# Where the pass-1 units stand between the score matmuls of an attention step

## What was changed

The ring entries of a step move from places 1 and 4 to places 0 and 3: a pass-1 unit is issued after the first score matmul of each pair and no longer after the second. Entries of the output projection and the small entries of VectorE and GpSimd that are scheduled in the same table move along; their order among themselves stays. No instruction is added or removed.

```diff
-UNIT_AT = (1, 4)
+UNIT_AT = (0, 3)
```

## What the kernel has to compute

```python
x = L0_attn_x                                # (4, 1024, 256) f32
xn = _layernorm(x, axis=-1)
# attention: 16 query heads, 2 key/value groups, head size 16
q = q * cos + rotate_half(q) * sin;  q = q * hd ** (-0.5)
k = k * cos + rotate_half(k) * sin
scores = jnp.einsum('bqhd,bkhd->bhqk', q, k_exp) * hd ** (-0.5)
attn = jax.nn.softmax(scores, axis=-1)
out = jnp.einsum('bhqk,bkhd->bqhd', attn, v_exp).reshape(b, s, d)
attention = out @ wo + bo
# feed-forward: silu gate, Walsh-Hadamard transform of the hidden layer
hidden = fwht(jax.nn.silu(xn @ W1.T) * (xn @ W3.T))
x = x + attention + hidden @ W2.T
```

## The kernel as it stood

| what | before |
|---|---|
| median of 3 executions | 1044.83 us (1043.95 to 1045.26) |
| the profiled execution, its own time | 1045.26 us |
| its span | 1043.4 us |
| mean granted clock of TensorE | 0.974 |
| TensorE busy (matmuls) | 961.8 us, 92% of the span |
| VectorE busy | 862.1 us, 83% |
| ScalarE busy | 669.6 us, 64% |
| GpSimd busy | 91.9 us, 9% |

### Profiler output for the unedited kernel

How to read it: one execution, slowest core, us unless ns; L and a number is a source line. 1 busy time by engine, 2 the same in 40 slices (tenths; PEclk the granted TensorE clock), 3 DMA queues, 4 the chain that set the end, 5 groups by cost and what they waited for, 6 DMA issues and landing times.

```text
span 1043.4 us, 20454 instructions
## 1 busy us (share of the span) xinstructions
PE 961.8 (92%) x8180; PEld 469.1 (45%) x8180; DVE 862.1 (83%) x1172; ACT 669.6 (64%) x1244; POOL 91.9 (9%) x157
## 2 busy tenths in 40 slices
PE   3789999999999959999999999999999999999993
PEld 3568879878888822222222222222222222222222
DVE  4976585685775689999999999999999999999921
ACT  3132241231322306998898898898898898898891
POOL 3410010110110000000000000000000000000000
PEclk9899999999999967999999999999999999999997
DMA  6010110101100211121121121121121221221101
GB/s 183 21 51 1 51 51 1 52 14 38 51 1 31 64 35 37 30 59 47 33 61 38 43 60 47 34 59 46 34 61 44 76 62 40 78 62 39 58 22 51
DMA packets 52240, 48.60 MB, mean 47 GB/s; under 512 B 21168, under 2 KB 37808, under 8 KB 52144
## 3 DMA queue, kind: packets, MB, share of 16 engines
q1 hardware_dynamic: 47280, 45.46, 15.7%
q10 hardware_dynamic: 4864, 1.84, 0.7%
HBM read 31.78 MB, written 11.01 MB: 41 GB/s over the span
## 4 chain that ended last, share of the span: by engine, by line
PE 46%; DVE 43%; ACT 4%; issue 4%; ACTq 1%; DMA 1%; SPq 0%; POOLq 0%; DVEq 0%
DVE negmax L889 29%; PE ps L950 17%; PE ps L1099 13%; PE ps L1082 7%; PE ps L1052 5%; DVE hid_p L793 4%; PE ps L1058 3%; DVE work L787 3%; ACT work L687 2%; ACT work L634 1%; ACT osum L675 1%; DVE stats L702 1%; DVE work L740 1%; ACTq L600 1%; DVE xn L714 1%
## 5 line engine op out<-in xcount | busy, mean ns | idle before, releaser
L687 ACT ACTIVATE work<-ps 128x512 f32<-128x512 f32 x1024 | 555.7, 597 | 95.6 <-PE ps L1082 81.7
L889 DVE TENSOR_REDUCE negmax<-ps 128x2 f32<-128x1024 f32 x512 | 585.8, 1211 | 2.7 <-PE ps L1052 1.7
L1099 PE MATMUL ps<-work,v 128*32 128x256 f32 x4096 | 328.1, 392 | 11.6 <-ACT osum L675 10.6
L1052 PE MATMUL ps<-k,w2h 48*128 48x512 f16 x1024 | 203.4, 391 | 15.6 <-DVE negmax L889 12.8
L1082 PE MATMUL ps<-q,k 50*128 50x512 f16 x1024 | 205.7, 389 | 0.2
L950 PE MATMUL ps<-xnt_p,w_p 128*128 128x512 f32 x768 | 192.0, 404 | 9.2 <-DVE work L787 5.2
L634 ACT ACTIVATE work<-ps 128x512 f32<-128x512 f32 x64 | 38.3, 598 | 226.6 <-PE ps L950 137.2
L1099 PEld LDWEIGHTS ps<-work,v 128*32 128x32 f32 x4096 | 81.2, 108 | 193.5 <-issue 113.1
L950 PEld LDWEIGHTS ps<-xnt_p,w_p 128*128 128x128 f32 x768 | 144.0, 192 | 41.7 <-DVE work L787 8.0
L1082 PEld LDWEIGHTS ps<-q,k 50*128 50x128 f16 x1024 | 51.0, 93 | 214.9 <-ACT work L687 185.9
L950 PE MATMUL ps<-w2t_p,hid_p 128*128 128x256 f32 x768 | 90.5, 279 | 2.6 <-DVE hid_p L793 2.0
(11 more groups left out here) (72 smaller groups left out, 419.7 us busy)
## 6 DMA issues: line engine op xcount, KB each, us to landing
qk_parts<-qkp SPq DMA_DIRECT2D x16, 384.0 KB, 2.9
w2h<-qk_parts SPq DMA_DIRECT2D x96, 64.0 KB, 2.8
k<-qk_parts SPq DMA_DIRECT2D x192, 32.0 KB, 1.9
q<-qk_parts SPq DMA_DIRECT2D x96, 64.0 KB, 2.3
x_in<-in_x SPq DMA_DIRECT2D x8, 512.0 KB, 3.5
x_in<-osum SPq DMA_DIRECT2D x128, 32.0 KB, 2.0
xn<-recip_rows SPq DMA_DIRECT2D x32, 128.0 KB
out<-y SPq DMA_DIRECT2D x3, 1024.0 KB, 6.0
```

Of the source, the lines that this page charges most:

```text
L687: nc.scalar.activation(prob[j % 2][:, h, :], ps[:, 4 + u % 3, :], ACT.Exp, scale=scale_reg).then_inc(exp_done, 1)
L889: nc.vector.tensor_reduce(negmax[m % 2][:, half, :, j, t % (ST // QB)], two, AX.X, ALU.max, negate=True).then_inc(ring_free, 1)
L1052: m = pe.matmul(two[:, e, :], q1[p][rows, j, t * P:(t + 1) * P], k1[p][rows, half * 512:(half + 1) * 512], start=True, stop=True)
L1099: m = pe.matmul(ps[VW * h:VW * (h + 1), 7, cols], v2[p][:, kt, :], prob[s % 2][:, h, cols], start=(kt == 0 and c == 0), stop=(kt == ST - 1 ...
```

## Expected

TensorE was to bound the loop: 1.34 to 1.37 us a half plus 0.05 for the output projection, about 1.40 against 1.205; 488 x 0.195 = 95 us more, thus 1140 us, range 1115 to 1160 us.

## Measured

New time over old: 1.0073, so slower.

The kernel after takes 1052.63 us (median, 1051.46 to 1053.09) against 1045.05 us (1043.95 to 1045.52) for the kernel before on the same chip: ratio 1.0073, 95% interval 1.0055 to 1.0090. It is slower, as forecast, but by 7.6 us and not by 95 us. The profiled execution after took 1049.41 us, its span is 1047.6 us, its mean clock 0.971.

What follows compares the result with a forecast made beforehand.

Steps and rivals of the forecast that it cites:

- 95 us: Attention loop: 512 halves less 24 units done before it leave 488 x 0.195 us more, thus 1140 us.
- the direction: Whole kernel: slower 0.94, within 0.2% 0.04, faster 0.02.
- issued in order, that is three slots where there were two: TensorE, each half with the unit between its scores: one slot more, 0.21 to 0.24 us.
- reading of the pairs: Pass-2 scores: the two of a pair, in different row halves, run side by side, x2 in 0.39 us; a unit's two also.
- the strongest way to the other side: Lone score still overlaps the neighbouring unit, or TensorE's distances hide slack: VectorE stays the bound, about 1039 us; faster had 0.02.
- The price of a slot: TensorE in a half: one slot more is 0.21 to 0.24 us, the score-to-unit distance.
- What bounds the loop: Attention loop: TensorE about 1.40 us a half after, against 1.205; VectorE (1.13) and ScalarE (1.12) then wait.
- The 1.13 us that the prediction took as TensorE's own: TensorE's half before: score pair to unit 0.24, unit to value group 0.32, value group to next pair 0.57 us.
- the projection (4.5 us in 100): Output projection on TensorE, 600 to 700 us: 4.5 us / 83 = 0.05 us added to each half.

## Afterwards

### Why the prediction had the direction right and the size wrong

**The main cause.** The kernel after is 0.73% slower (1052.63 against 1045.05 us) because 28 of the loop's 512 half steps (two scores, in 488 of them a pass-1 unit of two matmuls, and a value group) hold an output projection, whose full-height matmuls now stand between the two score matmuls. Each score then runs alone in its slot (0.22 us, the distance between two starts in one row half), and those halves grow from 2.274 to 2.487 us: 28 x 0.213 = 6.0 of the 6.8 us that the loop grew by. With those 28 halves alone put back as before, and the unit between the scores in the other 460 that hold one, the kernel took 1046.98 us against 1046.13 us, ratio 1.0013 (1.0003 to 1.0023). With the projection alone moved between the scores, and no unit, it took 1049.45 us against 1044.62 us, ratio 1.0049.

**The step that failed: "issued in order, that is three slots where there were two".** With the unit between the scores the issue order is upper-half score, upper-half unit matmul, lower-half unit matmul, lower-half score (upper and lower half of the array's rows). The prediction took this as the order of starts, and charged one slot more, 0.21 us or more of TensorE's time, to all 488 halves that hold a unit: 95 us net, where the kernel took 7.6 us more. In the trace of the kernel after, the unit's lower-half matmul starts at 600.185 us beside the upper-half score, 0.22 us ahead of the upper-half unit matmul that was issued before it, and that one starts at 600.404 us beside the lower-half score. It does so, by over 0.1 us, in 435 of the 460 halves with a unit alone between the scores; in the other 25 the unit started 0.15 us or more behind the first score. The four matmuls fill two slots in either order, and a half takes 1.113 us against 1.109. The Trainium skill, "TensorE: Matmul & The Clock Gate", section "Part 3: Packing small matmuls", says that matmuls start and end in program order. For the starts this trace shows otherwise, and the measurement decides. For the ends it fits, as far as semaphores show them: the first score's landed at 600.578 us, the unit's at 600.804 and the second score's at 600.838, in the order of issue. The unit's landed 0.02 us behind the recorded end of the later unit matmul, although the one that carries it had started 0.22 us earlier.

**What made the failed step plausible.** Its reading of the pairs was right: two matmuls in different row halves run side by side. In the kernel before the two scores of a pair start at 520.554 and 520.558 us. The same section of the Trainium skill says so for different row groups, and this trace agrees, with 0.004 us between the starts. But this shows which matmuls may overlap, not that the engine waits to start one behind a blocked one in the other half. The prediction named the overlap of a lone score with the neighbouring unit as the strongest way to the other side, with 1039 us, and left 0.06 for all outcomes that are not slower. That overlap is what the traces show, but the gain that it was to bring did not come either.

**The direction was luck.** The cost that was to make the kernel slower, a slot in each of 488 halves, was not there. What made it slower, the projection between the scores in 28 halves, the prediction did not look at.

**The price of a slot was right.** With both scores of a pair in one row half (one execution, 1221.28 us, of which about 90 us go with a lower clock in its first two iterations), three matmuls stand in that half, and a half takes 1.321 us against 1.109: 0.212 us, where the prediction had 0.21 to 0.24. That kernel's iteration of 64 halves grew by 10.85 us at the full clock. So TensorE has no slack to hide a slot, and had the new order cost one in all 488 halves, the loop would have grown by about 10.85 / 64 x 488 = 83 us (an estimate from that run), where the prediction had 95.

**What bounds the loop was right in substance.** TensorE and VectorE are within 2% of each other: 1.109 us a half where TensorE sets the pace, 1.131 us where VectorE does. The 1.13 us that the prediction took as TensorE's own came from a stretch that VectorE paced (and its lines give 0.23 us from score to unit and 1.12 in sum, which changes little). The shares of the chain that ended last are no measure of the change: they jump from TensorE 46% and VectorE 43% to 73% and 15%, for 0.7% of the time. With the 28 halves put back and the unit's lower half issued first they are 72% and 16%, although that kernel's time (ratio 1.0005) and its 1.109 us a half are those of before.

**What the prediction passed over.** It counted the projection (4.5 us in 100) as an addend and did not look at where it stands. It moved with the unit, to the place between the two scores, where full-height matmuls break a pair.

**What stays open.** With the 28 halves put back an iteration is still 0.16 us longer than before, and 0.10 us with the unit's lower half first as well; the difference is the 4 ns a half. In the trace the 0.10 us are a sum of gains and losses, these the largest: a half in which the unit between the scores waits for VectorE to free one of the ring's two places takes 0.16 us more, eight halves more than before are at VectorE's pace, 0.02 us more each, and one half takes 0.21 us less. Why VectorE sets the pace in more halves, and why a start against the issue order costs 4 ns, is open.

### What to carry to other kernels

Where matmuls use half of the rows, count the matmuls of each row half between two full-height ones, and charge the larger count: two cost 1.109 us a half here and three 1.321. The order of issue among them moved a half by 4 ns here, while one matmul too many in one half cost 212 ns. Before moving a table entry, look at everything that moves with it: a full-height matmul between two partners made each run alone here, for 0.213 us. And with a ring of two slots, changing which entry comes first can cost more than the slot it saves: the projection behind the unit waited 0.42 us for VectorE.

### What was unexpected in the hardware

- Starts out of issue order: the lower-half unit matmul started 0.22 us before the upper-half one issued ahead of it. With both scores of a pair in the upper half, the records show it start at 802.375 us, 0.01 us behind the first score and ahead of two matmuls issued before it, the second score at 802.591 us among them. Its semaphore landed at 803.207 us, 0.02 us behind the recorded end of the last of the two.
- The clock can stay at its lower level while TensorE is recorded as busy all the time (one execution of each kernel). In the four kernels compared (before, after, the 28 halves put back, both scores in one row half) the clock was 0.50 (1.2 GHz) from 380 to 390 us, where TensorE of the kernel before was busy 5.5 of 10 us. In 400 to 410 us it was granted 0.77 before and 0.85 after, but 0.50 with the 28 halves put back, whose first iteration took 78.56 us against 76.48 before. With both scores in one row half it stayed at 0.50 until about 614 us, from 400 us on with TensorE 100% busy, and cost about 90 us.

The stretch of that last kernel in which the clock rose again:

```profile
600.00:610.00 10.00, 10.00 (x49) 2.48 (x49) 5.08 (x5) 4.66 (x9) 0.65 (x3) 0.50 0.00 0
610.00:620.00 10.00, 10.00 (x69) 3.11 (x68) 7.25 (x9) 4.36 (x9) 0.00 (x0) 0.82 0.02 4
```

Nothing in the busy time tells these two stretches apart, and why the clock rose there and not 200 us earlier is open.
